# First attention of a fused cross-attention kernel: the L2 norm of its output by another route, and a new order of issue

**Profiler page.** How to read it: one execution, slowest core, us unless ns; L and a number is a source line. 1 busy time by engine, 2 the same in 40 slices (tenths; PEclk the granted TensorE clock), 3 DMA queues, 4 the chain that set the end, 5 groups by cost and what they waited for, 6 DMA issues and landing times. The chain is left out here.

```text
span 1364.2 us, 19506 instructions; the slowest of 8 cores (1344.7 to 1364.2 us)
## 1 busy us (share of the span) xinstructions
PE 1284.8 (94%) x6442; PEld 965.0 (71%) x6442; DVE 1132.9 (83%) x1547; ACT 956.1 (70%) x1674; POOL 1000.3 (73%) x768
## 2 busy tenths in 40 slices
PE   4899999999999999999999999999989489988899
PEld 2577777777777777777777777777668266665787
DVE  4999999999999999999999999999863477867521
ACT  4588788778788778878788778877764356766400
POOL 2589999999999999999999999999884133225300
PEclk9999999999999999999999999999999699987788
DMA  4766655555565445555556455555911510136301
GB/s 129 149 135 152 161 124 132 128 124 127 110 135 128 108 109 112 126 130 124 113 125 134 113 109 108 126 128 111 221 44 43 163 66 17 39 108 209 108 24 39
DMA packets 166760, 156.57 MB, mean 115 GB/s; under 512 B 11906, under 2 KB 145860, under 8 KB 165380
## 3 DMA queue, kind: packets, MB, share of 16 engines
q1 hardware_dynamic: 166660, 155.33, 48.1%
HBM read 78.74 MB, written 9.44 MB: 65 GB/s over the span
## 5 line engine op out<-in xcount | busy, mean ns | idle before, releaser
L676 POOL TENSOR_TENSOR a_q_T_lo<-a_q_T_raw,a_q_T_hi 128x512 fp32r<-128x512 f32 x256 | 329.4, 1287 | 52.9 <-ACT a_q_T_raw L989 52.9
L759 PE MATMUL a_qT_and_c<-a_k_expT,a_ctxT 128*128 128x512 f32 x512 | 265.5, 600 | 3.5 <-issue 2.9
L668 POOL TENSOR_TENSOR a_q_sm<-a_q_sm,a_q_inv 128x1024 f32<-128x1024 f32 x128 | 243.9, 1905 | 8.0 <-DVE a_q_inv L1153 8.0
L988 ACT CAST a_q_T_hi<-a_qT_and_c 128x512 fp32r<-128x512 f32 x256 | 150.0, 586 | 94.6 <-PE a_qT_and_c L767 91.8
L767 PEld LDWEIGHTS a_qT_and_c<-a_ident,a_q_sm 128*128 128x128 f32 x1024 | 125.8, 144 | 67.0 <-issue 57.8
L974 ACT ACTIVATE a_k_exp<-a_k_bank,a_k_neg 128x1024 f32<-128x1024 f32 x126 | 141.5, 1123 | 42.9 <-DVE a_k_neg L1129 42.9
L1129 DVE TENSOR_REDUCE a_k_neg<-a_k_bank 128x1 f32<-128x1024 f32 x126 | 150.2, 1192 | 19.1 <-PE a_k_bank L95 19.1
L1149 DVE TENSOR_REDUCE a_q_sum<-a_q_sm 128x16 f32<-128x1024 f32 x128 | 153.8, 1201 | 13.1 <-ACT a_q_sm L979 13.1
L1143 DVE TENSOR_TENSOR a_q_sm<-a_q_wide,a_q_neg 128x1024 f32<-128x1024 f32 x128 | 156.7, 1224 | 4.4
L1140 DVE TENSOR_REDUCE a_q_neg<-a_q_wide 128x16 f32<-128x1024 f32 x128 | 150.6, 1176 | 10.4 <-PE a_q_wide L95 10.4
L767 PE MATMUL a_qT_and_c<-a_ident,a_q_sm 128*128 128x128 f32 x1024 | 155.6, 275 | 2.0 <-ACT a_q_T_raw L989 2.0
(11 more groups left out here) (287 smaller groups left out, 2935.5 us busy)
## 6 DMA issues: line engine op xcount, KB each, us to landing
a_k_expT<-a_k_blocks SPq DMA_DIRECT2D x512, 128.0 KB, 3.2
a_ctx_raw<-in_ctx_dram SPq DMA_DIRECT2D x32, 512.0 KB, 7.3
a_x<-in_x_dram SPq DMA_DIRECT2D x32, 512.0 KB, 6.4
a_ctxT<-in_ctx_T_dram SPq DMA_DIRECT2D x32, 512.0 KB, 4.7
b_wq_raw<-in_L_xattn_Wq_dram SPq DMA_DIRECT2D x8, 512.0 KB, 10.0
wo_raw<-in_L_xattn_Wo_dram SPq DMA_DIRECT2D x4, 1024.0 KB, 11.8
sign_raw<-in_L_ffn_sign_dram SPq DMA_DIRECT2D x4, 1024.0 KB, 13.4
x_scratch<-a_o SPq DMA_DIRECT2D x4, 512.0 KB, 2.8
```

Source lines behind the costliest of these rows:

```text
L668: nc.gpsimd.tensor_tensor(sm, sm, q_inv[n % 2][:, :].unsqueeze(2).to_broadcast([P, 2 * H0, D0]), ALU.mult).then_inc(q_normed, 1)
L676: nc.gpsimd.tensor_tensor(lo, raw, hi.bitcast(F32), ALU.subtract).then_inc(q_low, 1)
L759: nc.tensor.matmul(c_bank[:, :], ctxT[i % 2][:, m], k_expT[i % 2][:, m], start=(m == 0), stop=(m == KT - 1)).then_inc(c_step, 1)
```

**Starting point.**

| | before |
|---|---|
| time, median of 3 executions | 1359.17 us (1358.28 to 1359.27) |
| profiled execution: span of its slowest core (core 4); it has no time of its own beside this | 1364.2 us |
| spans of the 8 cores in it | 1344.7 to 1364.2 us |
| PE busy | 1284.8 us (94%) |
| VectorE (DVE) busy | 1132.9 us (83%) |
| GpSimd (POOL) busy | 1000.3 us (73%) |
| ScalarE (ACT) busy | 956.1 us (70%) |
| mean granted TensorE clock, core 4 | 0.960 |

**Task.**

```python
# x, ctx_4096: (32, 128, 1024)
def _L0_xattn_ref(q, k, v, Wq, Wk, Wv, Wo, bo, g):   # q = layernorm(x), k = v = ctx_4096
    qh = einsum('bcn,oc->bon', q, Wq).reshape(b, 8, 64, -1)
    kh = einsum('bcn,oc->bon', k, Wk).reshape(b, 8, 64, -1)
    vh = einsum('bcn,oc->bon', v, Wv).reshape(b, 8, 64, -1)
    qh = softmax(qh, axis=-2) * 64 ** -0.5
    kh = softmax(kh, axis=-1)
    context = einsum('bhdn,bhen->bhde', kh, vh)
    out = einsum('bhde,bhdn->bhen', context, qh).reshape(b, 512, -1)
    out = einsum('bcn,oc->bon', out, Wo) + bo[None, :, None]
    norm = maximum(sqrt(sum(out * out, axis=1, keepdims=True)), 1e-12)
    return out / norm * g * sqrt(128)
```

**Modification.** The squares of a half are now summed by one fp32 product of a 128x128 matrix of ones with the 128x512 tile of squares, which leaves the sum in every partition at once. ScalarE turns it to a power of -0.5 in place in PSUM, as Exp(-0.5 * Ln(.)), and VectorE multiplies. GpSimd's power, VectorE's floor and the 8 transposes go. ScalarE's function table that holds Ln and Exp is loaded by hand, and the one with Tanh before the feed-forward. The gain is put into ScalarE's copy of the output, and 1/8 into the output weights, which takes one small VectorE instruction per batch away. The maxima and the sums of the query softmax are issued as pieces of their own, apart from the instructions that read them. All offsets in `AT` are new, with 128 steps to a batch in place of 32.

```diff
-TICKS = 4
+TICKS = 16
 TILE, PAIR, BATCH = TICKS, 2 * TICKS, KT * TICKS
-EVERY = {"norm_q": PAIR, "low_q": TILE, "turn_q": TILE, "add_to_c": TILE, "make_q": PAIR, "copy_q": TILE, "exp_q": PAIR, "invert_sum": PAIR, "less_max": PAIR}
+EVERY = {"norm_q": PAIR, "low_q": TILE, "turn_q": TILE, "add_to_c": TILE, "make_q": PAIR, "copy_q": TILE, "exp_q": PAIR, "sum_q": PAIR, "invert_sum": PAIR, "max_q": PAIR, "less_max": PAIR}
...
             def scale_gain():
                 pool.wait_ge(vo_loaded, 16 * 4)
-                nc.gpsimd.tensor_scalar(g_scaled[:, :], g[:, :], float(P) ** 0.5, None, ALU.mult).then_inc(s_gain, 1)
+                nc.gpsimd.tensor_scalar(gain[:, 0:1], g[:, :], float(P) ** 0.5 * NORM_SHIFT, None, ALU.mult).then_inc(s_gain, 1)
+                pool.wait_ge(s_gain, 1)
+                nc.gpsimd.tensor_tensor(gain[:, 1:2], gain[:, 0:1], bo[:, :], ALU.mult).then_inc(s_gain, 1)
...
-            def inverse_norm(i):
-                done(pool, n_floored, i)
-                done(pool, n_spread, 2 * i - 1)
-                nc.gpsimd.tensor_tensor(n_inv[:, :], n_max[:, :], minus_half[:, :], ALU.pow).then_inc(n_powed, 1)
...
-            def sum_squares(i):
-
-                done(pe, o_taken, 2 * i + 1)
-                for t in range(KT):
-                    mm = nc.tensor.matmul(o_bank[1][:, t:t + 1], sq[:, t * P:(t + 1) * P], ones[:, 0:1], start=True, stop=True)
-                mm.then_inc(n_ready, 1)
-
-            def spread_norms(i, half):
-
-                done(pe, n_powed, i)
-                for t in range(KT // 2):
-                    at = half * (KT // 2) + t
-                    mm = nc.tensor.transpose(o_bank[half][:, t * P:(t + 1) * P], n_inv[:, at:at + 1].to_broadcast([P, P]),
-                                             ident[:, :])
-                mm.then_inc(n_spread, 1)
+            def sum_squares(i, half):
+
+                done(pe, o_taken, 2 * i + half)
+                nc.tensor.matmul(o_bank[1 - half][:, :], ones[:, :], sq[:, half * HALF:(half + 1) * HALF], start=True,
+                                 stop=True).then_inc(sq_summed, 1)
...
+            nc.scalar.preload_act_table_set(LN_EXP)
...
             def take_out(i, half):
                 done(act, out_made, 2 * i + half)
+                done(act, sq_summed, 2 * (i - 1) + half)
                 if i == 0 and half == 0:
-                    act.wait_ge(vo_loaded, 16 * 4)
+                    act.wait_ge(s_gain, 2)
                 if half == 0:
-                    done(act, n_ready, i - 1)
-
                     done(act, x1_seen, 2 * (i - 2) + 1)
                     if 0 <= i - 2 < OWN:
                         landed(act, x1_stored, i - 2)
                 nc.scalar.activation(sq[:, half * HALF:(half + 1) * HALF], o_bank[1 - half][:, :], ACT.Square, bias=bo[:, :])
                 nc.scalar.activation(o_sb[i % 2][:, half * HALF:(half + 1) * HALF], o_bank[1 - half][:, :], ACT.Identity,
-                                     bias=bo[:, :]).then_inc(o_taken, 1)
+                                     bias=gain[:, 1:2], scale=gain[:, 0:1]).then_inc(o_taken, 1)
+
+            def log_norm(i, half):
+                done(act, sq_summed, 2 * i + half)
+                bank = o_bank[1 - half][:, :]
+                nc.scalar.activation(bank, bank, ACT.Ln, scale=NORM_SHIFT ** 2).then_inc(n_logged, 1)
+
+            def invert_norm(i, half):
+                done(act, n_logged, 2 * i + half)
+                bank = o_bank[1 - half][:, :]
+                nc.scalar.activation(bank, bank, ACT.Exp, scale=-0.5).then_inc(n_inverted, 1)
 
             def copy_vo():
                 act.wait_ge(s_vo_ready, 1)
                 for r in range(2):
-                    nc.scalar.copy(vo[:, r::2], o_bank[r][:, :].rearrange("p (h o) -> p h o", o=P)).then_inc(s_vo, 1)
+                    nc.scalar.mul(vo[:, r::2], o_bank[r][:, :].rearrange("p (h o) -> p h o", o=P),
+                                  float(D0) ** -0.5).then_inc(s_vo, 1)
...
+            def max_q(n):
                 done(dve, q_ready, 2 * n + 1)
                 qv = q_wide[:, :].rearrange("p (h d) -> p h d", d=D0)
                 nc.vector.tensor_reduce(q_neg[n % 2][:, :], qv, AX.X, ALU.max, negate=True).then_inc(q_maxed, 1)
...
+            def less_max(n):
+                qv = q_wide[:, :].rearrange("p (h d) -> p h d", d=D0)
                 done(dve, q_maxed, n)
...
-            def invert_sum(n):
+            def sum_q(n):
                 done(dve, q_exped, n)
                 nc.vector.tensor_reduce(q_sum[n % 2][:, :], q_sm[n % NPAIR][:, :].rearrange("p (h d) -> p h d", d=D0),
                                         AX.X, ALU.add).then_inc(q_summed, 1)
+
+            def invert_sum(n):
...
-                nc.vector.reciprocal(k_inv[:, :], k_sum[i % NKS][:, :]).then_inc(k_summed, 1)
-                done(dve, k_summed, i)
-                nc.vector.tensor_scalar(k_inv[:, :], k_inv[:, :], float(D0) ** -0.5, None, ALU.mult).then_inc(k_inverted, 1)
-
-            def floor_norm(i):
-                done(dve, n_ready, i)
-                done(dve, n_powed, i - 1)
-                nc.vector.tensor_scalar(n_max[:, :], o_bank[1][:, 0:KT], 1e-24, None, ALU.max).then_inc(n_floored, 1)
+                nc.vector.reciprocal(k_inv[:, :], k_sum[i % NKS][:, :]).then_inc(k_inverted, 1)
 
             def scale_out(i, half):
                 o = o_sb[i % 2][:, half * HALF:(half + 1) * HALF]
-                if i == 0 and half == 0:
-                    dve.wait_ge(s_gain, 1)
-                done(dve, n_spread, 2 * i + half)
-                nc.vector.scalar_tensor_tensor(o, o, g_scaled[:, :], o_bank[half][:, :], ALU.mult, ALU.mult).then_inc(o_scaled, 1)
+                done(dve, n_inverted, 2 * i + half)
+                nc.vector.scalar_tensor_tensor(o, o_bank[1 - half][:, :], 1e12 / NORM_SHIFT, o, ALU.min, ALU.mult).then_inc(o_scaled, 1)
```

More of the change, by code:

```diff
@@ L46 @@
 FFN_KEPT = 44 * 1024 // 4
+NORM_SHIFT = 256.0
+LN_EXP, EXP_TANH = "natural_log_exp_and_others", "exp_and_others"
 GELU_C = 0.7978845608028654
@@ L112 @@
 AT = {
[L113 to L127, removed]
@@ L128 @@
-    "high_own_ctxT2": 19, "high_own_ctxT3": 28, "copy_own_kv0": 50, "copy_own_kv1": 62, "copy_own_kv2": 69,
-    "copy_own_kv3": 90, "scale_keys": 52, "copy_routes": 54, "scale_route": 58, "copy_slot_values": 54,
[3 rows of a table removed]
-    "take_first_row": 39, "prepare_small": 57, "low_first": 62, "add_first_bu1": 73, "gelu_first": 90,
-    "pick_first": 91, "learn_first": 92, "low_wkv0": -2, "low_wkv1": -1, "low_wkv2": 2, "low_wkv3": 17,
-    "low_own_ctxT0": 15, "low_own_ctxT1": 23, "low_own_ctxT2": 38, "low_own_ctxT3": 42,
+    "load_x": -714, "store_x1": -186, "load_ctxT": -618, "load_ctx": -815, "shuffle_k": -538, "load_vo": -816,
@@ new lines @@
+    "load_ffn": -179, "load_first_x": -185, "load_first_small": -184, "load_own_ctxT": -554, "load_wkv": -477,
+    "load_slots": -281, "store_own_kv0": -183, "store_own_kv1": -182, "store_own_kv2": -181, "store_own_kv3": -180,
+    "row_scale": -181, "norm_q": 13, "add_x": 241, "low_q": 47, "low_xn": -89, "low_ctx": -305, "low_mix": 117,
+    "scale_gain": -2, "add_first": 242, "own_scale": 65, "make_out1": 158, "make_out0": 129, "turn_q": 13,
+    "mix_heads": 95, "make_k3": -180, "add_to_c": -43, "make_k1": -246, "make_k0": -277, "make_k2": -226,
@@ new lines @@
+    "make_q": -82, "sum_squares0": 159, "sum_squares1": 195, "make_vo": -159, "turn_first": 198, "up_first": 200,
+    "turn_first_query": 202, "score_first": 204, "turn_first_picked": 206, "mix_first": 207, "up_first_values": 208,
[3 rows of a table added]
+    "exp_q": -131, "make_xn": -226, "copy_c": -16, "exp_k0": -364, "exp_k3": -256, "exp_k2": -294, "high_wq": -393,
+    "copy_vo": -26, "high_uq0": 111, "high_uq1": 112, "make_first_h": 113, "high_first": 117, "copy_first_query": 119,
+    "copy_first_queryT": 120, "load_tanh": 116, "tanh_first": 127, "exp_first": 124, "copy_first_picked": 125,
[6 rows of a table added]
@@ L136 @@
+    "less_max": -247, "low_wq": -467, "low_uq0": 76, "low_uq1": 79, "own_variance": -326, "take_first_row": 78,
+    "prepare_small": 77, "low_first": 81, "add_first_bu1": 83, "gelu_first": 84, "pick_first": 82, "learn_first": 85,
+    "low_wkv0": -106, "low_wkv1": -104, "low_wkv2": -30, "low_wkv3": 61, "low_own_ctxT0": -84, "low_own_ctxT1": -49,
+    "low_own_ctxT2": 33, "low_own_ctxT3": 80,
 }
@@ L400, in layer0_attention @@
         vo = sb("vo", [P, H0, P])
-        g_scaled = sb("g_scaled", [P, 1])
+        gain = sb("gain", [P, 2])
         consts = sb("consts", [P, 3])
@@ L418, in layer0_attention @@
         mix_hl = landing("mix_hl", [P, T0, P])
-        sq, n_max, n_inv = sb("sq", [P, DM]), sb("n_max", [P, KT]), sb("n_inv", [P, KT])
+        sq = sb("sq", [P, DM])
         x1_stats = sb("x1_stats", [P, 2, 6])
-        wide_weights_end = sb("wide_weights_end", [P, 8])
+        wide_weights_end = sb("wide_weights_end", [P, 23])
```

(49 more changed lines are left out.)

**Outcome.** The edit saved 1.4% of the run time.

The changed kernel took 1339.18 us (median of 4 executions, 1333.55 to 1345.76) against 1358.72 us (4 executions, 1358.15 to 1359.27). The ratio is 0.9855, with a 95% interval of 0.9809 to 0.9901: faster. Two of its four executions took 1333.55 and 1333.90 us; in the two others (1344.47 and 1345.76 us) two to four cores show a lower granted TensorE clock (0.956 to 0.962).

What follows compares the result with a forecast made beforehand. The prediction took TensorE's matmul time per batch as the bound in the middle of the first attention: 1359.2 - 27 (matmul time saved) + 2 (new waits) = 1334 us, with a range of 1323 to 1348 us.

Steps and rivals of the forecast that it cites:

- TensorE bounds a batch, and the change shortens its matmul time by 0.84 us: First attention, TensorE always busy: 2.56 us of matmuls go, 1.72 us come, leaving 0.84 us a batch, 27 us over 32.
- VectorE, GpSimd and ScalarE keep up: First attention, per batch: ScalarE rises to about 91%, VectorE stays at about 94%, GpSimd falls; none overtakes TensorE on paper.
- VectorE's relief: First attention, per batch: VectorE loses the 0.92 us scaling of the key sums and the small floor.
- 2 us taken off for new waits, start and tail unchanged: Whole kernel: 2 us off the gain for new waits; start, tail and later stages barely change, as table loads are few.
- The way to the other side: First attention: norm's path on fuller ScalarE makes TensorE wait 1.2 us a batch, losing 38 us: 1370 us; slower, chance 0.06.

**Why the prediction was right, and where it was off.**

**TensorE bounds a batch, and the change shortens its matmul time by 0.84 us: right.** This is the main cause. Eight products with a column of ones (1.70 us of PE) and eight transposes (0.86 us) gave way to two fp32 products, forecast at 0.86 us each from another product of the same form and measured at 0.86 us each. A batch took 30.76 us before and 29.88 us after, 0.88 us less on the median of 8 cores, 27.3 us over the 31 intervals. What shows the cause is the run that puts only this time back, as four useless transposes ahead of each new product: a batch took 30.77 us, and the kernel 1.0048 times the time of before, with all the rest of the change in it and with no new wait on PE.

**VectorE, GpSimd and ScalarE keep up: right, but the margin was misjudged.** The forecast had VectorE at about 94% and ScalarE at about 91% of a batch; the trace has 92.8% (241.17 of 260 us) and 88.5%. It took that as enough and gave nothing for keeping the maxima and sums of q apart from their readers. But VectorE was next in line, and close. With the small key scaling put back and the maxima and sums issued directly ahead of their readers, VectorE was busy for 251.95 of 260 us on core 0, PE waited for it once a batch (0.2 us), and a batch took 30.25 us, which is 42% of the gain of 0.88 us lost; with the scaling alone put back it took 29.94 us. So with the scaling in place, issuing those pieces apart was worth 0.31 us a batch; without it this was not tried. The key scaling, which the forecast named as VectorE's relief (0.92 us a batch), is worth 0.06 us in the new order. Most of its 0.92 us was not work: put back alone it took 0.17 us, and the longer ones end each time with an instruction of GpSimd, as the last section shows.

**2 us taken off for new waits, start and tail unchanged: the size was right by chance, the place was not.** The forecast looked for new waits in each batch; in the steady part none reached PE. The loss came in the tail, which the forecast called barely changed. On the cores with a mean granted clock above 0.97 in both profiles (0, 1, 2, 3, 6, 7), the time from the last head mixes to the end is 328.9 us on the mean before and 332.5 us after, 3.6 us more. The later layers' products, which had stood between the last products of the last batch, are issued behind them now; PE idles, and its granted clock on core 0 is 0.72 over 30 us where it had been 1.00. That this is what makes the tail longer was not shown by a run. The start gave 2 us: the first head mixes come at 66.95 us in place of 68.9 us (medians).

**The sum.** 1358.7 - 27.3 - 2.0 + 3.6 = 1333.0 us. Two of the four executions took 1333.55 and 1333.90 us, and the forecast was 1334 us. The two others (1344.47 and 1345.76 us) lift the median to 1339.18 us; the sum has no term for them. The median lies inside the stated range of 1323 to 1348 us.

**The way to the other side** (PE waits 1.2 us a batch because the norm's path crosses the busier ScalarE and holds the PSUM banks, 1370 us) did not come about in the changed kernel, but it is real. With the same norm path and the old offsets of issue PE waited 5.5 us in each batch for the second half's scaling and a batch took 39.14 us; with the norm moved ahead, it took 32.91 us, and PE waited for ScalarE. So in these two placements the old order brings it about, and the new order is without it; other placements in the old order were not tried.

**What to carry to other kernels.**

Where one engine is busy through the whole steady part, cost a change by the distance from start to start of its instructions there, taken from an instruction of the same form; it was right to 0.01 us here. A busy share of 93% on the next engine is not 7% of room: with one instruction of 1.41 us more on VectorE in each batch and two of its pieces moved, 0.37 us of a gain of 0.88 us a batch was lost. Read the waits of the bound engine too: its busy share read 260.00 of 260 us with and without that loss. And when work moves to another engine, the order has to be made anew, steady part and tail apart: a piece of the next stage that seems out of place in the last batch may be what keeps TensorE busy and its clock up.

**What the runs showed of the hardware.**

A VectorE instruction on 128x4 elements (the scaling of the key sums) took 0.170 us (median of 32, core 0) when it alone was put back into the changed kernel, and 1.41 us (the same) when the maxima and sums of q were also issued directly ahead of their readers. Timelines of core 2 in the latter kernel, the small scaling on VectorE and then the GpSimd instruction of the same moment:

```profile
428.25 1.42 DVE L1170 TENSOR_SCALAR a_k_inv<-a_k_inv 128x4 f32<-128x4 f32 x1
458.46 1.41 DVE L1170 TENSOR_SCALAR a_k_inv<-a_k_inv 128x4 f32<-128x4 f32 x1
```

```profile
427.25 2.40 POOL L650 TENSOR_TENSOR a_ctx_lo<-a_ctx_raw,a_ctx_hi 128x1024 fp32r<-128x1024 f32 x1
...
457.45 2.39 POOL L650 TENSOR_TENSOR a_ctx_lo<-a_ctx_raw,a_ctx_hi 128x1024 fp32r<-128x1024 f32 x1
```

The small instruction starts 1.0 us into GpSimd's and ends with it, at 429.67 against 429.65 us and at 459.87 against 459.84 us, batch after batch. Where it took 0.170 us it started 0.13 us before the end of such an instruction, and it ended with it there too (453.92 against 453.88 us on core 0): what differs is how long before that end it starts. The kernel before, where it took 0.92 us on the mean, shows the same on core 2:

```profile
418.70 0.99 DVE L1161 TENSOR_SCALAR a_k_inv<-a_k_inv 128x4 f32<-128x4 f32 x1
```

```profile
417.27 2.40 POOL L701 TENSOR_TENSOR a_o<-a_x,a_o 128x1024 f32<-128x1024 f32 x1
```

It ends at 419.69 us, GpSimd's at 419.67 us. The Trainium skill (SBUF — State Buffer, Who interferes with whom) says that VectorE and GpSimd share a pair of SBUF ports, that one of them holds it for a whole instruction while the other blocks, and that a `tensor_scalar` of VectorE can be of the kind that needs it. The trace agrees in that the small one is let go when GpSimd's ends; it does not show in which mode it ran. For the reader of a profile: the mean of a tiny instruction on VectorE can be another engine's time, and changes when either is moved.

The granted clock behaved as a cost of its own: a pause of 2.64 us and one of 1.90 us of PE in the last batch were followed by products at 0.43 us from start to start, where they stand 0.23 us apart at full clock (997.60 to 998.03, and 1002.09 to 1002.32 on core 0).
